# GpSimd's weighting of a pair waits for VectorE's two-operand steps in a fused selective-scan kernel

## The diff under test

Of direction 1's steps, the first two dt/dtu steps move from behind scans 18 and 19 to behind scans 19 and 21 (the third stays behind 23); with `s2` behind scan 17, all four then stand behind the second scan of a pair. GpSimd's weighting of each of these four pairs (16/17, 18/19, 20/21, 22/23) waits, beside its old waits, until VectorE has done the step that stands behind the pair. The spread of the third state group of direction 1 moves from behind pair 9 to behind pair 11.

```diff
-DVE_AT = {'s1': (15, 16), 's2': 17, 'dt': (18, 19, 23)}
-POOL_AT = (6, 7, 9, 15)
+DVE_AT = {'s1': (15, 16), 's2': 17, 'dt': (19, 21, 23)}
+POOL_AT = (6, 7, 11, 15)
...
                 gp.wait_ge(c_load(d, q), 16)
                 gp.wait_ge(s["hs"], k + n)
+                if DVE_AT["s2"] in range(k, k + n):
+                    gp.wait_ge(s["s2"], DK + 1)
+                for i in range(DK):
+                    if DVE_AT["dt"][i] in range(k, k + n):
+                        gp.wait_ge(s["dtuv"], DK + i + 1)
                 if k >= 2 * NHB:
                     gp.wait_ge(s["ysum"], times(k - 2 * NHB))
                 weigh(k, n)
```

## The program it belongs to

```python
def _selective_scan(u, dt, A, B, C, D):
    def step(h, inp):
        u_t, dt_t, B_t, C_t = inp
        dA = jnp.exp(dt_t[..., None] * A)
        h = h * dA + dt_t[..., None] * B_t[:, None, :] * u_t[..., None]
        y = jnp.einsum('bdn,bn->bd', h, C_t)
        return (h, y)
    ...
    return y + u * D[None, :, None]

def _one_direction(xz, conv_w, conv_b, x_proj_w, dt_w, dt_b, A_log, D):
    ...
    dt = jax.nn.softplus(jnp.einsum('brl,dr->bdl', dt_r, dt_w) + dt_b[None, :, None])
    A = -jnp.exp(A_log)
    y = _selective_scan(xc, dt, A, Bm, Cm, D)
    return y * jax.nn.silu(z)
```

## The kernel as it stood

| engine | busy us | share of the span |
|---|---|---|
| TensorE matmul (PE) | 107.9 | 90% |
| VectorE (DVE) | 82.5 | 69% |
| ScalarE (ACT) | 69.9 | 58% |
| GpSimd (POOL) | 66.1 | 55% |

### Its profile

The page is one execution under the profiler, slowest core; times in us unless marked ns, Lnnn a source line. Parts: engine busy times, 40 slices in busy tenths (PEclk is TensorE's granted clock), DMA queues, the critical chain, the costliest instruction groups (busy, mean ns, idle before and its releaser), DMA issues.

```text
span 120.0 us, 1971 instructions; the slowest of 8 cores (116.4 to 120.0 us)
## 1 busy us (share of the span) xinstructions
PE 107.9 (90%) x695; PEld 75.4 (63%) x697; DVE 82.5 (69%) x143; ACT 69.9 (58%) x178; POOL 66.1 (55%) x61
## 2 busy tenths in 40 slices
PE   5988999867899999996897999999999799999992
PEld 1366886553556667674764667675858598585861
DVE  0003186599997867999999999789788832797031
ACT  4000558879499989899566799995000016943300
POOL 8200860430599996995859198998899601200000
PEclk9999999999999999999679999999999999965799
DMA  3999910039810000694000000000000000000001
GB/s 88 200 235 241 186 56 29 8 44 185 328 71 0 0 5 5 112 314 197 0 5 0 0 3 0 0 5 0 0 0 0 0 5 0 3 3 0 0 13 45
DMA packets 3642, 7.16 MB, mean 60 GB/s; under 512 B 1568, under 2 KB 2499, under 8 KB 3376
## 3 DMA queue, kind: packets, MB, share of 16 engines
q1 hardware_dynamic: 3632, 7.04, 23.5%
HBM read 6.83 MB, written 0.20 MB: 59 GB/s over the span
## 4 chain that ended last, share of the span: by engine, by line
PE 67%; DVE 12%; ACT 7%; DMA 6%; issue 5%; POOL 1%; SPq 1%; DVEq 0%; ACTq 0%; POOLq 0%
PE ps L816 65%; DMA early<-in_wtok 6%; DVE hs L651 5%; ACT dA L392 2%; DVE dtu L687 2%; DVE dt L683 1%; ACT spl L401 1%; ACT spe L399 1%; POOL hc L344 1%; DVE spr L676 1%; PE ps L1021 1%; ACT spe L397 1%; PE ps L1117 1%; DVE tap L711 1%; DVE zT L700 0%
## 5 line engine op out<-in xcount | busy, mean ns | idle before, releaser
L651 DVE TENSOR_TENSOR_SCAN hs<-dA,ps 128x456 f32<-128x456 f32 x48 | 49.9, 1086 | 6.5 <-ACT dA L392 4.2
L344 POOL TENSOR_TENSOR hc<-hs,cbc 128x912 f32<-128x912 f32 (+1 forms) x26 | 47.2, 1825 | 9.1 <-DVE hs L651 5.4
L392 ACT ACTIVATE dA<-dt,negA 128x226 f32<-128x226 f32 x96 | 37.2, 474 | 1.2 <-DVE dt L683 0.7
L816 PE MATMUL ps<-D,early 57*128 57x228 f32 x192 | 29.5, 400 | 3.6 <-DVE hs L651 2.5
L816 PE MATMUL ps<-c,hc 128*114 128x128 f32 x192 | 26.8, 285 | 0.5 <-POOL hc L344 0.5
L816 PEld LDWEIGHTS ps<-c,hc 128*114 128x114 f32 x192 | 21.1, 138 | 6.4 <-issue 4.6
L816 PEld LDWEIGHTS ps<-D,early 57*128 57x128 f32 x192 | 15.2, 187 | 13.3 <-DVE hs L651 5.7
L816 PE MATMUL ps<-warm 128*128 128x128 bf16 (+1 forms) x53 | 11.3, 369 | 1.7 <-POOL warm L287 1.3
L330 POOL TENSOR_TENSOR D<-eye,bT 128x456 f32<-128x456 f32 x8 | 7.9, 984 | 7.9 <-DVE dtu L638 6.2
L816 PEld LDWEIGHTS ps<-warm 128*128 128x128 bf16 x55 | 4.9, 118 | 7.3 <-issue 6.0
L508 ACT ACTIVATE zs<-ps 128x342 f32<-128x342 f32 x1 | 0.5, 456 | 13.1 <-PE ps L1048 13.1
(11 more groups left out here) (162 smaller groups left out, 140.7 us busy)
## 6 DMA issues: line engine op xcount, KB each, us to landing
cbc<-c_rows SPq DMA_DIRECT2D x2, 1368.0 KB, 9.8
cbc<-c_rows SPq DMA_DIRECT2D x2, 456.0 KB, 6.2
early<-in_wtok SPq DMA_DIRECT2D x2, 288.0 KB, 5.7
win<-in_win SPq DMA_DIRECT2D x2, 288.0 KB, 8.9
wqk<-in_wqk SPq DMA_DIRECT2D x1, 312.0 KB
wout<-in_wout SPq DMA_DIRECT2D x1, 288.0 KB, 9.1
c<-in_c SPq DMA_DIRECT2D x1, 262.0 KB, 8.5
early<-in_pat SPq DMA_DIRECT2D x1, 216.0 KB, 2.7
```

Source lines behind the costliest of these rows:

```text
L344: gp.tensor_tensor(o.rearrange("p (b n t) -> p b n t", b=n, t=T), x.rearrange("p (b n t) -> p b n t", b=n, t=T), c, ALU.mult).then_inc(s[" ...
L392: ac.activation(dst[:, n, :, lo:hi], bt(dt[:, d, i, :])[:, :, lo:hi], ACT.Exp, scale=negA[:, d, i, q * STATES + n:q * STATES + n + 1]).the ...
L651: ve.tensor_tensor_scan(o, a, b_, 0.0, op0=ALU.mult, op1=ALU.add).then_inc(s["hs"], 1)
L816: return pe.matmul(o, w, x, start=start, stop=stop, **kw)
```

## On the chip

New time over old: 0.975, so faster.

The changed kernel took 117.52 us, median of 5 runs (117.25 to 118.61), against 120.92 us for the kernel before: a ratio of 0.975, 95% interval 0.970 to 0.980, or 3.4 us less. The profiled execution took 117.76 us, with spans of 113.1 to 116.0 us on the eight cores; rows of after are those of core 7 (116.0 us) where no other core is named. VectorE's busy time fell from 82.5 to 78.7 us, with as many instructions as before. The pages give TensorE 67% of the chain that ended last before and 82% after, but most of that difference is the two cores: the chain of core 6 before begins with input transfers and ScalarE, that of core 7 after with TensorE. On core 0, which was at full clock in both profiles, TensorE's main line holds 60.9% of the chain before and 63.9% after.

The account below looks back on a forecast made before the run. VectorE was taken to set the pace in blocks 8 to 12, TensorE around them. 4.07 us less 0.4 leaves 3.7 on VectorE; TensorE's own 0.6 leaves 3.1: 120.9 - 3.1 = 117.8 us, range 116.6 to 119.4.

Parts of the forecast that it names:

- a step gets nothing until GpSimd has finished: Blocks 8 to 12: a VectorE two-operand step beside a running weighting stalls until it ends; product 2.05 us, alone 0.40.
- scans lose nothing: VectorE's scans running beside GpSimd's weightings show no such loss of time as the two-operand steps do.
- VectorE has 4.07 us less to do: Blocks 8 to 12: keeping GpSimd out of the steps removes 0.78 + 1.65 + 1.64 = 4.07 us from VectorE.
- 0.4 of it is lost again: Taken off VectorE's gain for TensorE's first dtu wait and steps meeting a weighting's tail, leaving 3.7 us.
- the two parts that were named: TensorE's first turn of dtu waits some 0.3 us for the first product; a step may meet the previous weighting's tail.
- TensorE can take up nearly all of it: TensorE can use VectorE's gain: it waited 0.90 and 1.48 us, and core 0 idled 3.87 us between 54 and 66.
- its own work in blocks 10 to 13 costs 0.6 us: TensorE's queue costs another 0.6 us; from block 13 TensorE is the limit again, 3.1 us earlier.
- The way to slower: Waits stretch GpSimd's turn; TensorE waits in four pairs, 0.8 us each, plus longer low clock: 122.5 us; slower 0.03.

## Afterwards

### Why the prediction was right: the collisions were priced from the rows, one later term was not

**The cause.** The kernel became 3.4 us faster because VectorE's subtractions and products of direction 1 (dt and dtu), which read two operands from SBUF, hardly meet a weighting of GpSimd (its multiplication of a pair of scanned blocks by C) any more. The six steps took 6.44 us before and 2.77 us after. With the waits taken out again and all else of the change kept, the products were back at 2.03 to 2.05 us and the kernel took 122.42 us, slower than the 120.73 us of the kernel before, measured beside it; with the waits alone it took 117.93 us. The waits carry most of the gain, and the new order needs them: on the cores at full clock the waits alone gave 2.45 us and the whole change 3.5.

**That a step gets nothing until GpSimd has finished: right.** The 0.40 us product took 2.05 us, and ended 0.25 us behind the end of a weighting that had begun 0.19 us before it. That alone can't tell a lock from a shared rate. With four weightings cut into two operations each, the product took 1.16 us and ended 0.26 us behind the first half: the hold is for one operation, and the engine that waits comes next. The Trainium skill says the same in "SBUF — State Buffer", section "Who interferes with whom": a VectorE instruction with two SBUF inputs contends with a GpSimd instruction that reads SBUF, and which of them blocks is a matter of issue order. It calls the port pair an exclusive lock. By that rule and by these rows nothing is shared in proportion.

**That scans lose nothing: right.** One of their two operands lies in PSUM, and they take 1.09 us with or without a weighting beside them. The kernel before has another such case, a step with one PSUM operand inside a weighting (core 6, GpSimd and then VectorE):

```profile
50.15 1.98 POOL L344 TENSOR_TENSOR hc<-hs,cbc 128x912 f32<-128x912 f32 x1
51.58 0.37 DVE L671 SCALAR_TENSOR_TENSOR spr<-ps,spe 128x228 f32<-128x228 f32 x1
```

It takes 0.37 us, as the subtraction of the same size does alone. The same page of the Trainium skill says that a VectorE instruction with at most one SBUF input, outside the modes with two ports, does not contend; the traces agree.

**That VectorE has 4.07 us less to do, and that 0.4 of it is lost again: right in size.** On core 0, where both kernels run alike up to there (s2, the step before the six, starts at 51.84 us before and at 51.94 after), the third product ends at 65.07 us before and at 61.51 after: 3.66 us sooner, counted from s2, where 3.7 was forecast. The 0.4 is there as well, but all of it is one of the two parts that were named: each subtraction still meets the tail of the weighting before it and takes 0.52 to 0.53 us instead of 0.37. The other part, TensorE's wait of 0.31 us for the first product, came as forecast and took nothing from VectorE.

**That TensorE can take up nearly all of it, and that its own work in blocks 10 to 13 costs 0.6 us: nearly all was taken up, but the 0.6 us was wrong in cause and size.** TensorE began its third turn (transpose) of dtu, in block 12, 3.65 us sooner by the same count, so nothing was lost up to there. A part was given back in block 14, and by GpSimd. The third spread (0.95 us, GpSimd's layout of B for a later group of states) now stands behind pair 11, in front of the weighting of pair 24, and GpSimd comes to it late, after 1.24 us idle up to the weighting of pair 22, which has to wait for VectorE's third product. TensorE then waits 0.51 us for the weighting of pair 24. The prediction looked only at when the spread's own result is wanted (block 17), and not at what queues up behind it. Net of what TensorE makes up, that wait costs 0.26 us: from the third turn of dtu to block 17 TensorE took 11.86 us, and 11.60 with the spread moved on behind pair 13, as long as in the kernel before. So 3.65 - 0.26 = 3.39 us is left at block 17 on core 0, and the kernel gained 3.40. That these agree to a hundredth is luck: the interval of the measured gain is about 2.4 to 3.6 us, and the slowest core also carries the late stretch of low clock. The forecast of 117.8 us was 0.3 too high because 0.6 was taken off where 0.3 was due.

**The way to slower did not come.** It had GpSimd late enough to hold up TensorE in four pairs, and more time at low clock, for which it named no size. The weighting of pair 18 starts 1.11 us behind its scans (56.23 against 55.12) and not 0.12 (57.44 against 57.32), but TensorE adds a pair two blocks later and waited for none of these; it waited once, behind the spread. Of the clock, the forecast had a real risk in view: the kernel with the new order and no waits lost 1.7 us, of which VectorE's longer steps explain 0.8.

### What to carry to other kernels

When a VectorE instruction of one shape has two durations in a trace (here 0.40 and 2.05 us), look for a GpSimd instruction across its start; if the VectorE instruction reads both its operands from SBUF, the excess was here the rest of that one GpSimd instruction, and it can be bought back by letting GpSimd wait for the short step (0.9 us of idle GpSimd against 1.65 us of VectorE here), or by cutting GpSimd's instruction in pieces (0.76 us of excess instead of 1.65, and no wait). It pays only where VectorE is on the chain and GpSimd has slack. Moving a helper instruction in a full queue is priced by what stands behind it, and not only by when its own result is wanted.

### What the runs showed of the hardware

- The block works in both directions. In the kernel before, VectorE's s2 (two SBUF operands, 0.90 us from 52.87) was running when the weighting of pair 16 began at 53.09; that weighting took 2.53 us instead of 1.97, and s2 lost nothing (it took 0.90 us in the changed kernel too, where the weighting waits for it; both times its first 0.2 us lie beside the end of a spread, so its time with GpSimd idle is not shown). VectorE and then GpSimd, core 6 before:

```profile
52.87 0.90 DVE L676 SCALAR_TENSOR_TENSOR spr<-spw,spr 128x684 f32<-128x684 f32 x1
53.09 2.53 POOL L344 TENSOR_TENSOR hc<-hs,cbc 128x912 f32<-128x912 f32 x1
```

- TensorE's granted clock fell from 2.4 to 1.2 GHz beside its waits in the middle of the kernel, but not on every core with the same idle time. With the waits alone, TensorE was busy for 2.15 to 2.18 of the 4 us from 54 to 58 on all eight cores. From 58 to 62 the mean granted clock was then 0.57 to 0.77 of full on seven of them (four had already fallen to 0.81 to 0.88 before 58) and 1.00 on core 5. In the changed kernel TensorE was busy for 3.68 or 3.69 us of 54 to 58, and no core lost its clock from 54 to 62.
- A late fall of the clock on one core sets the time of the whole kernel. In the changed kernel's profile the cores at a clock of 0.99 or more spanned 113.1 to 114.0 us, and those at 0.952 to 0.967 spanned 115.1 to 116.0.
